# A transformer kernel whose second attention keeps features on partitions, with batch moments merged from chunk statistics

### Which function is being tuned?

```python
h = tok(x)
h = h + L0_attn(layernorm(h))
# experts: all eight are computed, then weighted by a top-2 softmax
for e in range(8):
    y = y + (gelu(xn @ W1[e] + b1[e]) @ W2[e] + b2[e]) * w_full[..., e, None]
h = h + y
# soft attention, on x = layernorm(h)
q, k, v = x @ Wq + bq, x @ Wk + bk, x @ Wv + bv
score = softmax(einsum('bnd,bmd->bnm', q, k) / 64)
a = einsum('bnm,bmd->bnd', score, v) @ Wl + bl
mean = mean(a, axis=(0, 1));  var = mean((a - mean) ** 2, axis=(0, 1))
h = h + relu((a - mean) * rsqrt(var + 1e-5) * gamma + beta) + x
h = h + L1_ffn(layernorm(h))     # its gate needs the mean of layernorm(h) over the batch
```

### What was edited?

In the expert stage four up products of the next chunk are issued in a row, then the down products of two pairs, twice per chunk. In the soft attention the stages of a chunk are spread over four steps of a loop instead of two; Q is copied out by ScalarE instead of VectorE, GpSimd multiplies the probabilities by the inverse sum ahead of their transposition, and the operands of the last matmul are swapped, so that features lie on partitions. Each stored chunk gets one statistics instruction; one aggregate merges them, a small matmul joins the two halves, and scale and bias become one value per partition. ScalarE then applies them with the relu, TensorE turns the result back, and the layer norm of the chunk is formed from sums over the whole chunk: add, sum, centre, square (ScalarE), sum, root (GpSimd), scale.

```diff
@@ -234,18 +233,21 @@
             ring.plan("att", c + 1, ATT_Q)
     ring.plan("up", 0, [(f"e{e}", "A") for e in range(E)])
     for c in range(CHUNKS):
-        for k in range(PAIRS):
+        for half in (0, 1):
             if c + 1 < CHUNKS:
-                ring.plan("up", c + 1, [(f"e{e}", "A") for e in (2 * k, 2 * k + 1)])
-            ring.plan("down", c, [(f"k{k}", "V")])
-    ring.plan("soft", 0, [("q", "V"), ("k", "A"), ("v", "V"), ("s", "V")])
+                ring.plan("up", c + 1, [(f"e{4 * half + e}", "A") for e in range(4)])
+            ring.plan("down", c, [(f"k{2 * half + k}", "V") for k in (0, 1)])
+    for i in range(-2, CHUNKS + 1):
+        if 0 <= i + 1 < CHUNKS:
+            ring.plan("soft", i + 1, [("s", "V")])
+        if i + 2 < CHUNKS:
+            ring.plan("soft", i + 2, [("q", "A"), ("k", "A"), ("v", "V")])
+        if 0 <= i - 1:
+            ring.plan("soft", i - 1, [("o", "A")])
+        if 0 <= i < CHUNKS:
+            ring.plan("soft", i, [("pt", "A")])
     for c in range(CHUNKS):
-        if c + 1 < CHUNKS:
-            ring.plan("soft", c + 1, [("q", "V"), ("k", "A"), ("v", "V")])
-        ring.plan("soft", c, [("pt", "A")])
-        if c + 1 < CHUNKS:
-            ring.plan("soft", c + 1, [("s", "V")])
-        ring.plan("soft", c, [("o", "V")])
+        ring.plan("back", c, [("y", "V")])
...
@@ -719,50 +721,39 @@
             all_chunks(pool, moe_body, 4)
+            def normalise(ck):
+                pool.wait_ge(sm_inv, ck.c + 1)
+                p = pr[:, ck.u, :].rearrange("p (t j) -> p t j", t=CT)
+                nc.gpsimd.tensor_tensor(p, p, bc(rs[:, 1, :].unsqueeze(2), [P, CT, S]), ALU.mult).then_inc(sm_norm, 1)
             def soft_body(ck):
+                normalise(ck)
                 for n in norms_at(ck.c + 2 * CHUNKS):
                     roots_of(n)
                 for n in scales_at(ck.c + 2 * CHUNKS):
                     low_part(n)
                     add_x(n)
-                if has(ck, -1):
-                    accumulate(later(ck, -1))
-
...
-            def bn_apply(ck):
-                pool.wait_ge(bn_coef, 1)
-                nc.gpsimd.tensor_tensor(tiles_of(ao, ck), tiles_of(ao, ck), bc(bnA[:, :].unsqueeze(1), [P, CT, D]),
-                                        ALU.mult).then_inc(bn_app, 1)
-
-            def apply_body(ck):
-                if has(ck, 1):
-                    bn_apply(later(ck, 1))
-                roots_of(ck.c + 3 * CHUNKS)
-                if has(ck, -1):
-                    low_part(ck.c + 3 * CHUNKS - 1)
-
-            bn_apply(Chunk(0, 0, 0, False))
-            all_chunks(pool, apply_body)
-            low_part(4 * CHUNKS - 1)
+            pool.wait_ge(bn_var, 1)
+            inverse_root(bnc[:, 3:4], bnc[:, 2:3]).then_inc(bn_root, 1)
+            def root_dense(ck):
+                n = ck.c + 3 * CHUNKS
+                pool.wait_ge(d_var, ck.c + 1)
+                nc.gpsimd.tensor_scalar(rsum[:, n % 4, 0, :], rsum[:, n % 4, 1, :], 1.0 / D, EPS, ALU.mult, ALU.add
+                                        ).then_inc(ln_step, 1)
+                pool.wait_ge(ln_step, ln_base(n) + 1)
+                inverse_root(rstd[:, n % 4, :], rsum[:, n % 4, 0, :]).then_inc(ln_step, 1)
+            for i in range(CHUNKS + 2):
+                if i >= 2:
+                    low_part(i - 2 + 3 * CHUNKS)
+                if 1 <= i <= CHUNKS:
+                    root_dense(Chunk(i - 1, 0, i - 1, False))
...
+            def soft_qk(ck):
+                for k, (name, col) in enumerate((("q", "Q"), ("k", "K"))):
+                    act.wait_ge(ring_full, ring.filled(ck, "soft", name))
+                    if k == 0 and ck.c >= 2:
+                        act.wait_ge(ring_full, ring.filled(ck, "soft", "s", 2))
+                    nc.scalar.activation(qk[:, ck.u, k, :], bank_of(ck, "soft", name)[:, 0:256], ACT.Identity,
+                                         bias=bqk[:, k:k + 1], scale=scale_of(wscale, col)).then_inc(act_emptied, 1)
...
+            def soft_o(ck):
+                act.wait_ge(ring_full, ring.filled(ck, "soft", "o"))
+                copy(aoT[:, ck.c, :], bank_of(ck, "soft", "o")[:, 0:256]).then_inc(act_emptied, 1)
+            for i in range(-2, CHUNKS + 1):
+                if 0 <= i < CHUNKS:
+                    for n in turns_at(i + 2 * CHUNKS):
+                        x16_out(n, bank[6])
+                if 0 <= i - 1:
+                    soft_pt(Chunk(i - 1, (i - 1) % 2, i - 1, False))
+                if i + 2 < CHUNKS:
+                    soft_qk(Chunk(i + 2, i % 2, i + 2, False))
+                if 0 <= i - 1:
+                    soft_o(Chunk(i - 1, (i - 1) % 2, i - 1, False))
+                if 0 <= i + 1 < CHUNKS:
+                    soft_exp(Chunk(i + 1, (i + 1) % 2, i + 1, False))
+                if 0 <= i < CHUNKS:
+                    for n in scales_at(i + 2 * CHUNKS):
+                        high_part(n)
+            def apply_bn(c):
+                if c == 0:
+                    act.wait_ge(bn_coef, 1)
+                if c >= 2:
+                    act.wait_ge(ring_full, ring.filled(Chunk(c, c % 2, c, False), "back", "y", 2))
+                nc.scalar.activation(yT[:, c % 2, :], aoT[:, c, :], ACT.Relu, bias=bnc[:, 5:6], scale=bnc[:, 4:5]
+                                     ).then_inc(y_ready, 1)
+            def square(c):
+                n = c + 3 * CHUNKS
+                act.wait_ge(d_centred, c + 1)
+                if c >= 2:
+                    act.wait_ge(d_var, c - 1)
+                nc.scalar.activation(sqs[:, c % 2, :, :], xn[:, :, n % 4, 0, :], ACT.Square).then_inc(d_squared, 1)
+            apply_bn(0)
+            for i in range(CHUNKS + 3):
+                if i + 1 < CHUNKS:
+                    apply_bn(i + 1)
+                if i >= 3:
+                    x16_out(i - 3 + 3 * CHUNKS, bank[6])
+                if 2 <= i < CHUNKS + 2:
+                    high_part(i - 2 + 3 * CHUNKS)
+                if i < CHUNKS:
+                    square(i)
...
+            for i in range(-2, CHUNKS + 1):
+                if 0 <= i < CHUNKS:
+                    soft_sum(Chunk(i, i % 2, i, False))
+                    for n in norms_at(i + 2 * CHUNKS):
+                        statistics(n)
+                if 0 <= i + 1 < CHUNKS:
+                    soft_shift(Chunk(i + 1, (i + 1) % 2, i + 1, False))
+                if i + 2 < CHUNKS:
+                    soft_v(Chunk(i + 2, i % 2, i + 2, False))
+                if 0 <= i < CHUNKS:
+                    for n in scales_at(i + 2 * CHUNKS):
+                        scale(n)
+                if i == -1:
+                    add_experts(Chunk(CHUNKS - 1, 1, CHUNKS - 1, False))
+                if 0 <= i - 1:
+                    soft_stats(Chunk(i - 1, (i - 1) % 2, i - 1, False))
...
+                dve.wait_ge(bn_step, b[0])
+            MEAN, DELTA, VAR, ROOT, SCALE, BIAS = (bnc[:, k:k + 1] for k in range(6))
+            dve.wait_ge(bn_stat, CHUNKS)
+            v.bn_aggr(bmv[:, :], bst[:, :, :].rearrange("p c k -> p (c k)")).then_inc(bn_all, 1)
+            dve.wait_ge(bn_half, 1)
+            bn(v.tensor_scalar(MEAN, bank[7][:, 0:1], 0.5, None, ALU.mult))
+            bn(v.tensor_tensor(DELTA, bmv[:, 0:1], MEAN, ALU.subtract))
+            bn(v.tensor_tensor(DELTA, DELTA, DELTA, ALU.mult))
+            bn(v.scalar_tensor_tensor(out=VAR, in0=bank[7][:, 1:2], scalar=0.5, in1=DELTA, op0=ALU.mult, op1=ALU.add))
+            v.tensor_scalar(VAR, VAR, BN_EPS_ATT, None, ALU.add).then_inc(bn_var, 1)
+            bn(v.tensor_scalar(MEAN, MEAN, -1.0, None, ALU.mult))
...
-            def bn_add(ck):
-
-                dve.wait_ge(bn_app, ck.c + 1)
-                v.tensor_tensor(tiles_of(ao, ck), tiles_of(ao, ck), bc(bn_b[:, :].unsqueeze(1), [P, CT, D]), ALU.add
-                                ).then_inc(bn_step, 1)
-                dve.wait_ge(bn_step, ck.c * 2 + 1)
-                v.scalar_tensor_tensor(out=tiles_of(h, ck), in0=tiles_of(ao, ck), scalar=0.0, in1=tiles_of(h, ck),
-                                       op0=ALU.max, op1=ALU.add).then_inc(bn_step, 1)
-                if has(ck, -1):
-                    norm_dense(later(ck, -1))
-                statistics(ck.c + 3 * CHUNKS)
-
...
+            def centre(c):
+                ck, n = Chunk(c, c % 2, c, False), c + 3 * CHUNKS
+                dve.wait_ge(ring_full, ring.filled(ck, "back", "y"))
+                hc = tiles_of(h, ck)
+                v.tensor_tensor(hc, hc, bank_of(ck, "back", "y")[:, 0:256].rearrange("p (t d) -> p t d", t=CT), ALU.add
+                                ).then_inc(dve_emptied, 1)
+                ring.wait_emptied(dve, ck, "back", "y")
+                v.tensor_reduce(rsum[:, n % 4, 0, :], hc, AX.X, ALU.add).then_inc(d_sum, 1)
+                dve.wait_ge(d_sum, c + 1)
+                if c >= 4:
+                    dve.wait_ge(n_split, n - 3)
+                    dve.wait_ge(feat_done, c - 3)
```

(170 more changed lines are left out.)

125 lines of the change are left out of this document (25 added, 100 removed).

### What does the profiler show before the change?

How to read it: one execution, slowest core, us unless ns; L and a number is a source line. 1 busy time by engine, 2 the same in 40 slices (tenths; PEclk the granted TensorE clock), 3 DMA queues, 4 the chain that set the end, 5 groups by cost and what they waited for, 6 DMA issues and landing times.

```text
span 691.3 us, 14211 instructions
## 1 busy us (share of the span) xinstructions
PE 546.9 (79%) x5179; PEld 293.4 (42%) x5179; DVE 411.7 (60%) x1209; ACT 377.6 (55%) x737; POOL 302.6 (44%) x506
## 2 busy tenths in 40 slices
PE   2786558848999999759999999779813447899996
PEld 0242235635677776224333333367601334333332
DVE  4045333665655865338797666659976673555565
ACT  1002433957788888757666766334433767355441
POOL 7003254324566565365666667622225882600000
PEclk9975668988999999989999999869955557899999
DMA  9674111100000021033342432000000000001111
GB/s 174 111 161 96 31 31 32 32 1 2 2 3 2 3 84 47 7 105 106 95 124 77 148 115 92 0 2 2 3 0 1 0 1 1 8 16 24 24 23 31
DMA packets 45654, 31.50 MB, mean 46 GB/s; under 512 B 33985, under 2 KB 35841, under 8 KB 45585
## 3 DMA queue, kind: packets, MB, share of 16 engines
q1 hardware_dynamic: 44848, 29.89, 17.1%
q0 software_dynamic: 736, 0.70, 0.6%
HBM read 26.12 MB, written 4.46 MB: 44 GB/s over the span
## 4 chain that ended last, share of the span: by engine, by line
PE 55%; POOL 14%; issue 13%; DVE 9%; ACT 5%; DMA 2%; SPq 1%; POOLq 0%; DVEq 0%; ACTq 0%
PE bank L1506 50%; POOL rstd L618 6%; POOL late L700 4%; PE bank L1608 2%; DMA stage<-in_x_dram 2%; DVE st L1164 2%; ACT arena L887 1%; POOL xcat L664 1%; DVE xn L1179 1%; DVE late L1312 1%; ACT xn L813 1%; PE bank L1615 1%; POOL rstd L641 1%; PE bank L1971 1%; DVE mv L1167 1%
## 5 line engine op out<-in xcount | busy, mean ns | idle before, releaser
L887 ACT ACTIVATE arena<-bank,b1c,wscale 128x512 f32<-128x512 f32 x128 | 93.7, 776 | 47.6 <-PE bank L1506 47.0
L1506 PE MATMUL bank<-x16all,whi 128*128 128x512 f16 (+1 forms) x320 | 109.9, 377 | 3.9 <-ACT arena L887 1.7
L1506 PE MATMUL bank<-x16all,wlo 128*128 128x512 f16 (+1 forms) x320 | 108.9, 373 | 0.0
L700 POOL TENSOR_TENSOR late<-late 128x512 f32<-128x512 f32 x48 | 60.9, 1269 | 62.0 <-DVE late L1312 60.8
L1608 PE MATMUL bank<-ident,xcat 128*128 128x128 f16 x256 | 29.6, 249 | 73.2 <-POOL xcat L664 55.2
L618 POOL TENSOR_TENSOR rstd<-rstd,minus_half 128x4 f32<-128x4 f32 x80 | 84.0, 1050 | 6.3
L1506 PE MATMUL bank<-arena,w 128*64 128x512 f32 x256 | 71.6, 641 | 4.0 <-ACT arena L887 3.9
L779 ACT ACTIVATE x16all<-bank 128x512 f16<-128x512 f16 x64 | 38.0, 594 | 51.2 <-PE bank L1608 51.1
L1312 DVE SCALAR_TENSOR_TENSOR late<-bank,cols,stage 128x512 f32<-128x512 f32 x64 | 47.0, 741 | 31.4 <-PE bank L1506 30.5
L1200 DVE COPY arena<-bank 128x512 f32<-128x512 f32 x80 | 52.5, 686 | 19.8 <-PE bank L1506 19.6
L1506 PEld LDWEIGHTS bank<-x16all,whi 128*128 128x128 f16 (+1 forms) x320 | 29.2, 103 | 79.1 <-ACT arena L887 37.2
(11 more groups left out here) (223 smaller groups left out, 1021.4 us busy)
## 6 DMA issues: line engine op xcount, KB each, us to landing
stage<-expert_weights SPq DMA_DIRECT2D x128, 128.0 KB, 3.0
stage<-in_x_dram SPq DMA_DIRECT2D x8, 576.0 KB, 6.8
tokens<-late SPq DMA_DIRECT2D x8, 256.0 KB, 2.0
h<-tokens SPq DMA_DIRECT2D x8, 256.0 KB, 3.0
out_dram<-h SPq DMA_DIRECT2D x16, 128.0 KB, 2.0
arena<-in_L_ffn_W_dram SPq DMA_DIRECT2D x2, 256.0 KB
w<-in_L_ffn_W_dram POOLq DMA_DIRECT2D x1, 256.0 KB, 6.4
x32all<-in_L_attn_Wo_dram SPq DMA_DIRECT2D x2, 128.0 KB, 8.4
```

The source lines that it names most:

```text
L700: nc.gpsimd.tensor_tensor(y[:, 0, :], y[:, 0, :], y[:, k, :], ALU.add).then_inc(tree_step, 1)
L887: nc.scalar.activation(gbuf[:, ck.u, e, :], bank_of(ck, "up", f"e{e}")[:, :], ACT.Gelu, bias=b1c[:, e:e + 1], scale=scale_of(wscale, "W1") ...
L1506: return mm(out, lhsT, rhs, start=start, stop=stop)
```

### How long did it take before?

| view | value |
|---|---|
| profiled execution | 693.12 us, span 691.3 us |
| busy share | TensorE 79%, VectorE 60%, ScalarE 55%, GpSimd 44% |
| granted TensorE clock, mean | 0.874 of full speed |
| 312 to 449 us | most of the expert stage |
| 449 to 503 us | soft attention |
| 503 to 522.5 us | batch moments and coefficients |
| 522.5 to 578 us | normalisation, addition and last layer norm |
| 578 to 691 us | dense mixture |

### What was expected?

The prediction took TensorE to bound the expert stage and VectorE, with ScalarE and TensorE close, the soft attention. Experts -6, soft attention -3, moments -16 and last layer norm +8 gave -17 us on 701: 684 us, range 674 to 695.

### What happened to the run time?

Run time went down by 2.5%.

| | before | after |
|---|---|---|
| median of 4 runs each, us | 700.1 (698.69 to 701.62) | 682.82 (680.55 to 683.6) |
| ratio, 95% interval | | 0.9747 [0.9713, 0.9782] |
| profiled execution, us (its span) | 693.12 (691.3) | 683.44 (681.6) |

So the traces are used here for durations inside a stage, and the timed runs for totals.

What follows compares the result with a forecast made beforehand.

Steps and rivals of the forecast that it cites:

- Moments: Between soft attention's last sum and first use of the coefficients, 19.4 us should fall to 4 us: 15 to 16 us saved.
- Expert order: Expert stage: two down pairs ahead of the turn cover most of TensorE's wait for GpSimd; half counted, 6 us less.
- Soft attention: Soft attention: VectorE, busy 29.7 of 32 us, is relieved; 0.25 us a chunk less two more pipeline steps, 3 us saved.
- Last layer norm: Last layer norm: VectorE waits for GpSimd's root; 3.6 to 3.9 us a chunk against 3.22, 8 us more with fill and drain.

### Why was the prediction right in its sum and wrong in one of its steps?

The change made the kernel 17.3 us faster (700.1 to 682.82 us), and the forecast was 17 us, as a sum of four stages. The main cause of the outcome is the passes over the whole tensor that no longer stand between the soft attention and what follows it: 15.8 us in the traces.

- **Moments, forecast 15 to 16 us less: right.** Before, the whole tensor was centred, squared and summed after the last chunk, while TensorE ran four matmuls in 19.4 us. The change collects one statistics instruction per chunk during the attention and merges them. From the last output of the attention to the first use of the coefficients the trace has 4.1 us instead of 19.9, 15.8 us less. In the kernel before with 60 of the 64 tiles left out of these passes, and nothing else changed, this stretch took 8.3 us and the timed kernel 10.2 us less, so 11.6 of the 15.8 us are the passes and they lay on the path. The other 4.2 us are the shorter chain of small steps, which no run tested alone.
- **Expert order, forecast 6 us less: right in its mechanism and size, not in the reason for counting only half.** Before, TensorE waited 7.4 us in ten chunks at the turn, where it transposes a layer-normed chunk, for the low half of the fp16 split that GpSimd computes. Four ups and two downs ahead of the turn cover that: a steady chunk takes 8.84 us instead of 9.71, and the stage 139.1 instead of 145.4, 6.3 us less. All of this is gained in its second half; up to the eighth chunk both kernels need 68.4 us. The forecast halved the gain because ScalarE's gelus might not keep up; what the trace of the first half shows in the kernel after is six waits of TensorE, 4.7 us, for VectorE's weighing. Alone in the kernel before the order gave 9.4 us in timed runs, taken out of the kernel after it cost 5.0 us, and the stage changed by 6.3 and 5.7 us. What helps is where the turn stands, more than the merging: with ups and downs in twos and ones as before and the turn one pair later, a chunk took 8.97 us, the stage 137.6 us, and the kernel as long as the kernel after.
- **Soft attention, forecast 3 us less: wrong.** The step said that VectorE, busy 29.7 of 32 us, sets the pace, so that taking work from it would give 0.25 us a chunk, of which two more pipeline steps would take a part. VectorE's share fell to 20.39 of 27 us and the chunk stayed at 2.68 us at full clock (2.67 before), so relieving VectorE gave nothing. TensorE left no room for it: it was busy 30.14 of 32 us before and 26.07 of 27 after. The pace goes with its clock, 4.47 us a chunk at half clock, and there with its work: with half of the projection matmuls left out the chunk took 3.84 us. At full clock no run changed TensorE's work, so that it sets the pace there rests on its busy share. The deeper pipeline costs at its beginning, 6.3 us instead of 4.0 from the last addition of the experts to the first copy of turned probabilities; behind the last of these copies it is 1.9 us in both. In all, three traces of the old code took 51.7, 53.8 and 55.6 us for the stage and four of the new code 55.8 to 56.9 us: 0.2 to 5.2 us more instead of 3 us less. In the old code the clock goes with most of this spread: in the same 10 us of two kernels that differ only behind the stage, TensorE ran 216 matmuls at a granted clock of 0.95 and 141 at 0.50.
- **Last layer norm, forecast 8 us more: right.** A chunk was forecast at 3.6 to 3.9 us and took 3.64; the stage took 64.2 us instead of 57.4, 6.8 us more. Four of VectorE's five passes took the 0.42 us that the forecast counted, the centring 0.66 us. VectorE waits 1.41 us in every chunk for the root that GpSimd can begin only when VectorE has summed the squares. With the statistics of tiles put back, and the result turned back two chunks ahead instead of one, the chunk took 3.05 us and the kernel 671.86 us, 8.8 us below the kernel after by the ratios. So this part of the change is a loss that the moments paid for.

The traces sum to -6.3 + 5.2 - 15.8 + 6.8 and 0.4 elsewhere, 9.7 us, not 17.3. The difference is on the side of before: its traced execution took 693.12 us, its timed runs 700.1. Part of it may be the clock. In the traced execution it was 0.95 in a window of the soft attention where another run of the same code had 0.50 and took 55.6 us for the stage instead of 51.7, 3.9 us more. And among 20 executions of the kernel before on two other chips the fastest, 693.24 us, had a mean granted clock of 0.874, as the traced one had, and the two slowest, 701.25 and 701.32 us, had 0.861 and 0.860. The timed runs of the comparison have no trace, so this is not shown for them, and at least 3.7 us are not placed. So it is partly luck that the forecast met the total within 0.3 us: the soft attention was missed by 3 to 8 us, and the stages as traced add up to 9.7 us, or 13.6 with the longest trace of the old soft attention.

### What carries over to other kernels?

A pass over everything that must wait for the last chunk is the first thing to take apart: statistics per chunk that can be merged turn it into a handful of short instructions. When two engines are both over 90% busy in a stage, as VectorE and TensorE were here in 32 us of the soft attention, do not count on a gain from relieving one before the other is shown to have slack. A loop that hands one chunk back and forth between two engines pays the time of both and the hand-overs, here 3.64 us a chunk. Putting another chunk between the last sum on VectorE and the first use of GpSimd's root is the obvious thing to try; no run here tries it.

### What did the hardware show that was not expected?

- Less matmul work made a stage slower. With half of the projection matmuls left out, the soft attention took 65.7 us instead of 56.9: the granted clock stayed at 0.50 for the whole stage while TensorE was recorded busy 48.58 of 50 us, and ten timed runs agree within 3.4 us. With all of them it rose to 1.00 after 470 us. Why it rose in one and not in the other is open. The Trainium skill, in "TensorE: Matmul & The Clock Gate", section "Part 1: The HAM clock gate", states that the clock has two values, 1.2 and 2.4 GHz, set by how busy the engine has been recently. The levels of 0.50 and 1.00 in these traces agree.
- The same section calls the warm-up run-variable. These traces agree: in two kernels that differ only behind the soft attention, the clock between 466 and 476 us was 0.95 in one and 0.50 in the other, and the stage took 51.7 and 55.6 us.
- GpSimd's power function on four columns took 1.18 us on average in the last layer norm before, where VectorE was adding beside it, and 1.01 us after, where VectorE waits for it; whether VectorE is the cause was not tested. For one column it took 0.56 us.
